# Feed-forward stage: the second layer's mask issued one pipeline step sooner, GpSimd's two additions swapped

### What is the reference?

```python
fx = f_n.reshape(b, s, nh, d)                      # nh = 4 heads of d = 16
pm = fx == 0
hx = jnp.where(pm, 0.0, fx @ fc1_w.T + fc1_b)
hx = jax.nn.relu(hx)
hx = jnp.where(pm, 0.0, hx @ fc2_w.T + fc2_b)      # the second layer and its mask
hx = layernorm(hx + fx, fnorm_g, fnorm_b)          # the sum, then a variance over d
fout = hx.reshape(b, s, h)
fg = jax.nn.softmax(fout @ fgate_w.T, axis=-1)     # the gates
ffn = (fout.reshape(b, s, nh, d) * fg[..., None]).reshape(b, s, h)
h = h + ffn                                        # the stream's addition
```

### What was edited?

VectorE's list has `second` for group `i - 1` between `variance` and `logits`, in place of group `i - 2` at the head of the step. GpSimd does `add_stream` first and then `total`, for group `i - 1` in place of `i - 2`. The waits inside the functions are the same, and so are all lists of TensorE, ScalarE and SyncE.

```diff
--- before.py
+++ after.py
@@ -1241,7 +1241,7 @@ gpsimd
-        steps(pool, [(2, total), (4, add_stream)])
+        steps(pool, [(4, add_stream), (1, total)])
@@ -1297,7 +1297,7 @@ vector
-        steps(dve, [(2, second), (3, scaled2), (1, hidden), (4, gates), (2, variance), (3, logits)])
+        steps(dve, [(3, scaled2), (1, hidden), (4, gates), (2, variance), (1, second), (3, logits)])
```

### What did one profiled run look like?

How to read it: one execution, slowest core, us unless ns; L and a number is a source line. 1 busy time by engine, 2 the same in 40 slices (tenths; PEclk the granted TensorE clock), 3 DMA queues, 4 the chain that set the end, 5 groups by cost and what they waited for, 6 DMA issues and landing times.

```text
span 1033.5 us, 24935 instructions
## 1 busy us (share of the span) xinstructions
PE 937.5 (91%) x8968; PEld 606.7 (59%) x8968; DVE 778.8 (75%) x2259; ACT 506.7 (49%) x916; POOL 284.9 (28%) x401
## 2 busy tenths in 40 slices
PE   2877969976999999999999999999999999868885
PEld 1877959974555555555555555555555555435554
DVE  4588846676778888888888888888888887737775
ACT  0111233333556555655566556655655565426663
POOL 3000044411023223322332233223322332243443
PEclk9986589997999999999999999999999999969997
DMA  4255300000000000000000000000000000000112
GB/s 111 79 126 128 98 2 2 1 1 22 14 23 14 13 14 23 14 13 14 23 14 13 14 23 14 13 14 23 14 14 14 23 14 14 3 0 21 48 45 52
DMA packets 52853, 29.07 MB, mean 28 GB/s; under 512 B 41954, under 2 KB 44402, under 8 KB 52738
## 3 DMA queue, kind: packets, MB, share of 16 engines
q1 hardware_dynamic: 40194, 20.82, 8.2%
q10 hardware_dynamic: 12544, 6.71, 2.5%
HBM read 13.87 MB, written 4.19 MB: 17 GB/s over the span
## 4 chain that ended last, share of the span: by engine, by line
PE 68%; DVE 3%; issue 2%; POOL 2%; ACT 1%; SPq 0%; DMA 0%; POOLq 0%; ACTq 0%
PE bank L1054 13%; PE bank L1066 12%; PE bank L1073 11%; PE bank L1042 9%; PE bank L1028 7%; PE bank L1058 3%; PE bank L1043 3%; PE bank L1010 2%; POOL c_qk L1237 2%; PE bank L1018 2%; PE bank L1371 2%; PE bank L1385 1%; PE bank L1364 1%; DVE c_qk L1257 1%; ACT c_p L950 1%
## 5 line engine op out<-in xcount | busy, mean ns | idle before, releaser
L950 ACT ACTIVATE c_p<-bank 128x1024 f32<-128x1024 f32 x256 | 248.1, 1021 | 250.2 <-PE bank L1058 250.2
L804 DVE TENSOR_REDUCE c_nmax<-bank 128x4 f32<-128x512 f32 (+3 forms) x512 | 226.1, 484 | 56.1 <-PE bank L1043 54.1
L744 POOL TENSOR_TENSOR c_oz<-c_oz,c_gs 128x256 f32<-128x256 f32 x128 | 78.3, 645 | 485.8 <-DVE c_gs L846 485.8
L1054 PE MATMUL bank<-c_qk 32*128 32x512 f32 x1024 | 146.0, 640 | 1.1 <-DMA c_qk<-c_nmax_t 1.1
L1042 PE MATMUL bank<-c_kbd,c_qk 128*128 128x512 bf16 (+3 forms) x512 | 137.9, 309 | 2.5 <-DVE c_nmax L804 2.5
L1066 PE MATMUL bank<-c_p,c_v 128*32 128x512 f32 x1024 | 136.4, 604 | 4.0 <-ACT c_p L950 3.9
L1073 PE MATMUL bank<-w_sel,c_om 128*128 128x84 f32 x1024 | 137.4, 277 | 0.8 <-DVE c_om L813 0.8
L1073 PEld LDWEIGHTS bank<-w_sel,c_om 128*128 128x128 f32 x1024 | 124.1, 191 | 18.1 <-DVE c_om L813 1.7
L1054 PEld LDWEIGHTS bank<-c_qk 32*128 32x128 f32 x1024 | 40.0, 182 | 107.8 <-ACT c_qk L936 50.3
L813 DVE TENSOR_TENSOR c_om<-bank,c_live 128x512 f32<-128x512 f32 x128 | 88.1, 688 | 18.7 <-PE bank L1066 12.1
L1043 PE MATMUL bank<-w_tri,w_onehot 128*128 128x128 bf16 x512 | 94.7, 217 | 0.0
(11 more groups left out here) (190 smaller groups left out, 1439.4 us busy)
## 6 DMA issues: line engine op xcount, KB each, us to landing
c_kbd<-c_qk SPq DMA_DIRECT2D x128, 64.0 KB, 2.0
a_id_rows<-in_x SPq DMA_DIRECT2D x16, 256.0 KB, 3.4
a_id_rows<-in_x ACTq DMA_DIRECT2D x16, 256.0 KB, 3.6
c_qk<-c_nmax_t SPq DMA_DIRECT2D x256, 4.0 KB
out_h<-c_qk SPq DMA_DIRECT2D x16, 256.0 KB, 2.6
a_pe_rows<-in_table SPq DMA_DIRECT2D x64, 32.0 KB, 2.5
a_pe_rows<-in_table ACTq DMA_DIRECT2D x64, 32.0 KB, 2.5
cst<-in_consts SPq DMA_DIRECT2D x1, 642.0 KB, 4.6
```

Source lines behind the costliest of these rows:

```text
L744: i = pool.tensor_tensor(o, o, w.to_broadcast([T, NE, NH, D]), ALU.mult)
L804: i = dve.tensor_reduce(nmax[:, u, b // 2, :, b % 2, a], MB[(3 * b + j) % 2][:, at:at + NH * w] .rearrange("p (n w) -> p n w", n=NH), X, A ...
L950: act.activation(P[:, b % 2, 2 * h:2 * h + 2, :].rearrange("p n c -> p (n c)"), banks[:, 2 * h * 512:(2 * h + 2) * 512], ACT.Exp).then_inc ...
L1054: pe.matmul(ps[n], K[r, q, b, :], Q[r, q, b, :], start=True, stop=False, skip_group_check=True)
```

### How long did it take before?

| what | before |
|---|---|
| median of 3 runs | 1036.1 us |
| the profiled execution's own time | 1035.35 us |
| its span in the trace | 1033.5 us |
| PE busy in the span | 937.5 us (91%) |
| DVE busy | 778.8 us (75%) |
| ACT busy | 506.7 us (49%) |
| POOL busy | 284.9 us (28%) |
| granted TensorE clock, mean | 0.951 of full speed |

### What was predicted before the run?

VectorE was to become the limit: 4.44 us busy plus some 1.0 us of new waits, 5.45 us a step, 0.5 less, sixteen times, so 8 us, perhaps 1 more from the drain: 1028 us, range 1023.5 to 1033.

### Faster or slower?

New time over old: 0.9928, so faster.

| what | before | after |
|---|---|---|
| median | 1036.14 us (6 runs, 1035.51 to 1038.15) | 1029.03 us (6 runs, 1026.51 to 1031.77) |
| ratio | | 0.9928, 95% interval 0.9909 to 0.9948 |
| profiled execution's own time | 1035.35 us | 1029.29 us |
| its span in the trace | 1033.5 us | 1027.5 us |
| granted TensorE clock, mean | 0.951 | 0.944 |

The kernel is 7.1 us faster. Set side by side, the instruction orders of the two traces are the same on TensorE, ScalarE, SyncE and GpSimd. GpSimd's edit is none: the sum of group `i - 2` at the head of a step and the sum of group `i - 1` at the tail of the step before are the same place in its queue. On VectorE one thing differs: the mask of the second layer used to come right behind the logits of another group and now comes right ahead of them.

What follows compares the result with a forecast made beforehand.

Steps and rivals of the forecast that it cites:

- Mask and sum would leave the stretch between logits and centering matmuls: Feed-forward step: second layer's mask, made one step earlier, and GpSimd's sum leave the chain of waits, about 2.07 us.
- The first mask would get back 0.42 us and bring VectorE's busy time to 4.44 us: VectorE, feed-forward step: first layer's mask no longer slowed beside GpSimd's sum, 1.10 to 0.68 us; busy 4.86 to 4.44 us.
- New waits of 1.0 us a step: VectorE, each step: about 0.3 us for the first layer's ReLU, 0.3 to 0.7 for the second layer's bias.
- VectorE would become the limit: Feed-forward step after the change: VectorE, 4.44 us busy plus some 1.0 us of new waits, bounds it at 5.45 us.
- The way to slower: Moved mask slowed to 1.10 us beside GpSimd's stream addition, first mask still slow: 6.28 us a step, 1041 us; slower 0.05.
- The sum for the whole: Whole feed-forward stage: 0.5 us less a step, taken sixteen times, so 8 us.
- The drain may give 1 more: End of the feed-forward pipeline: possibly 1 us gained beyond the 8 us from the steps.

### Why was the prediction right in its time, and in which steps it was not?

**The main cause.** VectorE's queue had an idle wait of 0.91 us in each step, for TensorE's final product, with the logits at its end; the second layer's mask stood behind the logits and GpSimd's sum (1.27 us) behind the mask, and the centering matmuls needed that sum. The change only swaps mask and logits. The mask now runs in what was idle time, and the sum starts early enough that nothing waits for it. In the steady part a step fell from 5.96 to 5.40 us, and the stretch of the feed-forward in which masks and logits are swapped from 83.3 to 74.9 us. The time fell from 1036.1 to 1029.0 us; with VectorE's list alone changed it was 1029.1 us.

**The 0.56 us of a step, by runs.** Three differences add up to it:

| step, us | difference, us | what it shows |
|---|---|---|
| 5.96 to 5.61 | -0.35 | kernel before with half of the sum: the sum no longer ends last |
| 5.61 to 5.21 | -0.40 | that kernel against the changed one with the whole sum and a short stream addition, so more than one thing differs and the parts are read from the two chains: the sum bounds neither, and the mask's 0.60 us between logits and normalisation is gone; 0.19 of it comes back as longer pieces on TensorE (0.94 for 0.86, 1.05 for 0.94 us) |
| 5.21 to 5.40 | +0.19 | the full stream addition on GpSimd, which slows the moved mask |

**Mask and sum would leave the stretch between logits and centering matmuls.** Right, and it is what the chain of waits shows. The 2.07 us that the prediction read on the chain for them was their length, not their worth: halving the sum in the kernel before shortened it by 0.54 us and the step by 0.35, since a second path, over normalisation and transposes, was that close behind. The trace before had a sign of it, which the prediction's "TensorE idle for their results" passed over:

```profile
964.27 0.65 PE L1378 MATMUL bank<-cst,c_qk 128*128 128x128 f32 x4 [0.63 <-DVE c_qk L1269]
965.01 0.97 PEld L1371 LDWEIGHTS bank<-cst,c_qk 128*128 128x128 f32 x8 [0.32 <-POOL c_qk L1237]
```

The longer idle time of the matmuls, 0.63 us, was for the normalisation (L1269) ahead of the transposes (L1378). For the sum (L1237) only the weight loads of the centering matmuls (L1371) waited, and those 0.32 us are near the 0.35 us that halving it gave. With the change made, the same halving gave nothing (1030.2 us beside 1029.1).

**The first mask would get back 0.42 us and bring VectorE's busy time to 4.44 us.** This step failed. The first mask did fall from 1.10 to 0.69 us, but the same delay went to the moved mask, 0.68 before and 1.24 and 1.00 in turn after, because it now runs beside GpSimd's other addition. VectorE's busy time stayed: 5.40 us less 0.54 us of waits is 4.86 us a step, the 4.86 of before. The windows of one step say the same, 4.72 us busy before and 4.84 and 4.54 in turn after (overlapping instructions counted once); columns are window, its length, and the busy time of PE, PEld, DVE, ACT and POOL, clock, DMA share and GB/s, first the kernel before:

```profile
962.94:968.90 5.96, 5.17 (x29) 3.37 (x28) 4.72 (x15) 4.09 (x8) 2.54 (x2) 1.00 0.18 47
```

then the kernel after:

```profile
957.43:962.95 5.52, 4.95 (x31) 3.39 (x30) 4.84 (x13) 3.98 (x9) 2.79 (x3) 1.00 0.18 48
962.95:968.22 5.27, 4.90 (x30) 3.33 (x29) 4.54 (x13) 4.09 (x9) 2.30 (x3) 1.00 0.21 54
```

**New waits of 1.0 us a step.** Over-sized, with the upper end of its own two terms (0.3, and 0.3 to 0.7) taken: 0.28 us in one step and 0.27 + 0.52 in the next, 0.54 on average. The wait for the second layer's bias, put at 0.3 to 0.7, is 0.27 us in every second step and none in the others. The two errors, 0.42 too little busy time and 0.46 too much waiting, cancel: 5.45 us was forecast, 5.40 measured. The time, 1028 against 1029.0 us, was closer than its terms, and that part of it is luck.

**VectorE would become the limit.** Only in part. In the two steps from 957.43 to 968.22 us, 10.79 us, the chain of waits has 4.86 us on TensorE (transposes, centering and second layer, 0.66 + 0.89 + 0.88 in each step), 4.15 on VectorE and 1.40 on ScalarE: a loop over three engines, in which VectorE still idles 0.54 of 5.40 us.

**The way to slower.** It named the mask slowed beside the stream addition, and that happened, at a price: with the addition cut to an eighth the step was 5.21 us and the kernel took 1026.4 us. It also needed the first mask to stay slow, which it did not, and 1.0 us of waits. The delay moved; it did not double.

**The sum for the whole.** The prediction took its 0.5 us sixteen times; the swap is made fourteen times. Those fourteen steps, from the second mask to the last, took 1016.39 - 933.12 = 83.3 us before and 1011.40 - 936.50 = 74.9 after, all at full clock: 8.4 less, where fourteen times 0.56 are 7.8, as the first two of them are shorter still after the change (4.87 and 5.20 us).

**The drain may give 1 more.** The drain is the stretch behind the last mask, in which the last groups finish. It was 1.0 us shorter, 17.1 to 16.1, but that is no hit: TensorE's granted clock fell to 0.50, its lower level of 1.2 GHz, from 1018.5 to 1021.5 us, in the middle of the drain, before the change, and only from 1022 us on, near its end, after. The chain of waits before, then the windows before and after (columns as above):

```profile
1012.74 1.16 PE bank L1371 x8
1014.76 1.14 PE bank L1385 x8
1018.47 2.07 PE bank L1371 x8
1020.54 1.61 PE bank L1385 x8
```

```profile
1018.50:1021.50 3.00, 3.00 (x14) 3.00 (x15) 1.04 (x3) 1.29 (x2) 1.27 (x1) 0.50 0.01 3
```

```profile
1011.40:1022.00 10.60, 5.22 (x38) 4.21 (x36) 7.37 (x28) 3.80 (x10) 4.49 (x4) 1.00 0.24 60
```

The centering matmuls (L1371) and the final product (L1385) took 2.07 and 1.61 us at the lower clock and 1.16 and 1.14 one group earlier at the full one, 1.4 us less. The last group's gates (L1297), too, came 4.48 us behind the gates before them, against 3.74 after the change, 0.7 less. At the clock of the other trace the drain before would thus have been 17.1 - 1.4 = 15.7 us, or 15.0 with the 0.7 off as well (estimates), no longer than the 16.1 after. Two more traces bear this out: the kernel before with half of the sum, at full clock until 1019 us, had a drain of 15.8 us, and the changed order with half of the sum, at 0.50 from 1016.5 us on, one of 17.1. TensorE had been busy for 3.42 of the 5.26 us up to 1018.0 in the trace in which the clock then fell, and for 5.22 of 10.60 us in the one in which it held; why it fell where it did is open.

**What the medians say.** The start of the pipeline, from the first layer's first mask to the second group's mask, was 12.5 us before and 13.0 after. Here too the clock differs: it rose 9 us behind that first mask in the one trace and 10 us in the other, and in the kernel before with half of the sum it also rose after 10 us, with a start of 12.9. At an equal clock the stage before would have taken 12.9 + 83.3 + 15.0 to 15.7 us, some 111.2 to 111.9 us, 7.2 to 7.9 more than after (an estimate). The medians differ by 7.1 and in the second session by 7.7 us. The stretch ahead of the stage, the same code, ended at 920.5 to 923.6 us in six profiled executions, so single executions wander by some 3 us there. Where the clock falls in the executions without a trace is not known, so whether a small rest has another cause is open.

### What carries over to other kernels?

In a software pipeline, look for the place in an engine's queue where it waits idle for another engine, and ask which ready instruction stands right behind that wait with a consumer of its own: swapping the two puts that instruction into idle time and starts the consumer's chain sooner. The length of an operation on the chain is not what its removal gives; shorten it in the kernel as it stands, and the step shows how near the next path is. When an instruction moves, check what the neighbour engine runs beside its new place, since a contention seen at the old place may just move along. Before a stretch is compared between two traces, look at the granted clock in it: here the 1.0 us by which the drain was shorter went with the clock. And write both orders out over several steps before reading much into an edit: a change of group offset and list position together can be no change at all, as it was on GpSimd.

### What did the runs show of the hardware that was not expected?

A mask that begins while GpSimd's instruction runs ends a fixed time behind that instruction, wherever in it the mask began. In the kernel after, the stream addition ends at 956.85 + 1.27 = 958.12 and the mask at 957.43 + 1.24 = 958.67; in the next step they end at 963.40 and 963.95. In the kernel before it was GpSimd's sum, 963.70 + 1.26 = 964.96, and the first mask, 964.41 + 1.10 = 965.51. Each time it is 0.55 us. In all six traces it is 0.54 to 0.56 us for every mask that began 0.17 to 0.84 us into a GpSimd instruction and over 0.2 us before its end, be that instruction 0.61, 0.72 or 1.27 us long. Of its 0.69 us such a mask thus has 0.55 still to do when GpSimd ends: it got 0.14 us of work done in an overlap of 0.28 to 0.83 us. The later the mask starts inside the addition, the shorter it looks, which explains 1.00 beside 1.24 us.

The Trainium skill, "SBUF — State Buffer", section "Who interferes with whom", says that a VectorE instruction with two SBUF inputs contends with a GpSimd instruction that reads SBUF, and that one with at most one SBUF input (outside the two-port modes) does not. The trace agrees on both: the masks read two large SBUF tiles and are held up, while the variance beside the stream addition kept its 0.68 us (956.69), and the normalisation, which reads PSUM and the small `d_rstd`, took 0.68 us beside the sum in the kernel before.

The second surprise is that a pipeline with constant work settled into steps of 5.52 and 5.27 us in turn, to within 0.02 us from 952 us on. With the stream addition cut to an eighth, the steps were 5.20 or 5.21 us, all alike; the alternation is thus made by that hold-up. How one step hands it to the next was only read from the trace: after a long mask the first layer's mask waits 0.28 us, after a short one 0.52 us.
